# Gated cross-attention and feed-forward: another order of projections and attention units, and other ways for the weights

## What was changed

The first two value products now come ahead of the keys, then three groups of keys. The query weights come in one transfer whose rows are 8 KB long (each partition gets four neighbouring rows of the weights, and the first normalization writes its tile in the matching order); before, they came in two transfers by groups of columns. The reordering of the key weights goes from ScalarE to GpSimd, the spreading of the inverses from VectorE to ScalarE. Short and long units stand in another order, with new lists on every engine for it; the first up products come before the end of the last unit. The warm-up has 12 products instead of 14. The core of the diff:

```diff
-    UNITS = [(0, 0), (0, 1), (1, 0), (0, 2), (1, 1), (0, 3), (1, 2), (1, 3)]
+    UNITS = [(0, 0), (0, 1), (1, 0), (0, 2), (0, 3), (1, 1), (1, 2), (1, 3)]
...
+    TURNS = [("hidden", 0), ("hidden", 1), ("probs", 0, 0), ("probs", 0, 1), ("inverse", 0), ("probs", 1, 0),
+             ("probs", 1, 1), ("probs", 2, 0), ("probs", 2, 1), ("inverse", 1), ("probs", 2, 2), ("probs", 2, 3),
+             ("inverse", 2), ("probs", 3, 0), ("probs", 3, 1), ("probs", 4, 0), ("inverse", 3), ("probs", 4, 1),
+             ("probs", 5, 0), ("inverse", 4), ("probs", 5, 1), ("probs", 5, 2), ("probs", 5, 3), ("inverse", 5),
+             ("probs", 6, 0), ("probs", 6, 1), ("probs", 6, 2), ("probs", 6, 3), ("second", 0), ("probs", 7, 0),
+             ("probs", 7, 1), ("inverse", 6), ("probs", 7, 2), ("probs", 7, 3), ("inverse", 7), ("second", 1)]
+
+    ACT_TURNS = [0, 1, 3, 4, 6, 9, 10, 11, 12, 14, 16, 17, 19, 21, 22, 23, 26, 27, 28, 31, 32, 33, 34, 35]
+    DVE_TURNS = [2, 5, 7, 8, 13, 15, 18, 20, 24, 25, 29, 30]
...
-    WARM_UP = 14
+    WARM_UP = 12
...
+            sp.dma_start(wv[:, :], wkvT[:, D:2 * D]).then_inc(wv_in, 16)
             sp.dma_start(x_res[:, 0, :], x[0:P, :]).then_inc(x_in[0], 16)
-            sp.dma_start(wk_raw, wkvT[:, 0:D]).then_inc(wk_in, 16)
-            sp.dma_start(x_res[:, 1, :], x[P:2 * P, :]).then_inc(x_in[1], 16)
-            sp.dma_start(wv[:, :], wkvT[:, D:2 * D]).then_inc(wv_in, 16)
-            sp.dma_start(wq_raw[:, :, P:D], wqT[:, P:D].rearrange("(k p) o -> p k o", p=P)).then_inc(wq_rest, 16)
+
+            sp.dma_start(wq_raw[:, :, :], wqT.rearrange("(p k) o -> p k o", k=KD)).then_inc(wq_in, 16)
...
             for _ in range(WARM_UP):
                 nc.tensor.matmul(score_banks[0][:, 0, 0:P], ones[:, :], ones[:, :], start=True, stop=True)
             pe.wait_ge(ctx_in, 16)
+            pe.wait_ge(wv_in, 16)
+            project_values(0, products_bank)
+            project_values(1, project_bank)
             pe.wait_ge(wk_ordered, 1)
-            project_keys(0)
+            pe.wait_ge(v_ready, 1)
+            project_keys(0, products_bank)
+            pe.wait_ge(v_ready, 2)
+            project_keys(1, project_bank)
+            pe.wait_ge(k_ready, 1)
+            project_keys(2, products_bank)
             pe.wait_ge(consts_ready, 1)
             turn_hidden(0)
-            project_keys(1)
-            pe.wait_ge(k_ready, 1)
-            project_keys(2)
-            pe.wait_ge(k_ready, 2)
+            turn_hidden(1)
+            pe.wait_ge(k_ready, 3)
+            project_keys(3, products_bank)
+            wait_turned(pe, turn_of("hidden", 0))
             pe.wait_ge(wq_ordered[0], 1)
-            wait_turned(pe, turn_of("hidden", 0))
-            project_queries(0, slice(0, P), products_bank)
-            turn_hidden(1)
+            project_queries(0, slice(0, P), project_bank)
+            wait_turned(pe, turn_of("hidden", 1))
+            pe.wait_ge(k_ready, 4)
+            project_queries(0, slice(P, T), products_bank)
             pe.wait_ge(q_ready, 1)
             unit_scores(0)
-            pe.wait_ge(k_ready, 3)
-            pe.wait_ge(wv_in, 16)
-            project_values(0)
             pe.wait_ge(wq_ordered[1], 1)
-            wait_turned(pe, turn_of("hidden", 1))
-            project_queries(1, slice(0, T), products_bank)
+            project_queries(1, slice(0, T), project_bank)
             turn_probs(0, 0)
             turn_probs(0, 1)
             pe.wait_ge(q_ready, 2)
             unit_scores(1)
-            pe.wait_ge(v_ready, 1)
-            project_queries(0, slice(P, T), project_bank)
+            turn_inverses(0)
...
+            project_out(0, 3)
             turn_inverses(5)
+            pe.wait_ge(att_ready, 5)
             unit_products(5)
             turn_probs(6, 0)
-            turn_probs(6, 1)
-            project_out(0, 3)
-            unit_scores(7)
-            turn_inverses(6)
-            turn_probs(6, 2)
             pe.wait_ge(x2_ready, 1)
             project_out(1, 0)
+            turn_probs(6, 1)
+            unit_scores(7)
+            turn_probs(6, 2)
             turn_probs(6, 3)
             project_out(1, 1)
+            turn_second(0)
             turn_probs(7, 0)
+            pe.wait_ge(att_ready, 6)
+            unit_products(6)
             turn_probs(7, 1)
-            unit_products(6)
-            turn_probs(7, 2)
-            turn_probs(7, 3)
-            project_out(1, 2)
-            turn_inverses(7)
-            unit_products(7)
-            turn_second(0)
-            project_out(1, 3)
-
+            turn_inverses(6)
 
             pe.wait_ge(exp_ready, HEADS * NU)
             wait_pieces(pe, range(GATING))
             wait_turned(pe, turn_of("second", 0))
             up(0)
+            turn_probs(7, 2)
+            turn_probs(7, 3)
+            project_out(1, 2)
+            pe.wait_ge(att_ready, 7)
+            unit_products(7)
+            turn_inverses(7)
             up(1)
+            project_out(1, 3)
+
+            pe.wait_ge(att_ready, 8)
+            down(0)
             up(2)
-
-            pe.wait_ge(att_ready, NU)
-            down(0)
+            down(1)
+            up(3)
+            down(2)
             turn_second(1)
-            up(3)
-            down(1)
+            down(3)
...
-            down(10)
+            down(10, [0])
             down(11)
+            down(10, [1])
             down(12)
...
+            def spread_inverse(n):
+                act.wait_ge(inverse_step, n + 1)
+                if n >= 2:
+                    act.wait_ge(turned_ps, turn_of("inverse", n - 2) + 1)
+                copy(spread[n % 2][:, :].rearrange("p (h d) -> p h d", h=HEADS),
+                     inverses[:, n, :].unsqueeze(2).broadcast_to([P, HEADS, HD]), inverse_ready)
...
-            act.dma_start(wq_raw[:, :, 0:P], wqT[:, 0:P].rearrange("(k p) o -> p k o", p=P)).then_inc(wq_first, 16)
+            act.dma_start(wk_raw, wkvT[:, 0:D]).then_inc(wk_in, 16)
+            act.dma_start(x_res[:, 1, :], x[P:2 * P, :]).then_inc(x_in[1], 16)
             act.dma_start(first_weight[:, :], key_weight[0:1, :].broadcast_to([P, 1])).then_inc(weight_in, 16)
-            act.wait_ge(wk_in, 16)
-            copy(in_order(wk[:, :]), heads_first(wk_raw), wk_ordered)
-            keys_out(0)
+            values_out(0, products_bank)
+            values_out(1, project_bank)
+            keys_out(0, products_bank)
+            keys_out(1, project_bank)
+            keys_out(2, products_bank)
             hidden_out(0)
-            keys_out(1)
-            keys_out(2)
-            queries_out(1, 0, slice(0, P), products_bank)
             hidden_out(1)
-            exponentials(0, [0])
-            values_out(0)
-            exponentials(0, [1, 2, 3])
-            queries_out(2, 1, slice(0, T), products_bank)
-            exponentials(1, [0])
+            keys_out(3, products_bank)
+            queries_out(1, 0, slice(0, P), project_bank)
+            exponentials(0)
+            queries_out(3, 1, slice(0, T), project_bank)
+            queries_out(2, 0, slice(P, T), products_bank)
+            spread_inverse(0)
...
+                hidden, to = x_res[:, tt, :], normed[:, tt, :]
+                if rstd_made is ln1_rstd:
+
+                    hidden, to = hidden.rearrange("p (j k) -> p k j", k=KD), to.rearrange("p (k j) -> p k j", k=KD)
+                nc.vector.tensor_scalar(to, hidden, moments[:, tt, 0:1], rstd[:, tt:tt + 1], ALU.subtract, ALU.mult
+                                        ).then_inc(done, 1)
...
-                dve.wait_ge(inverse_step, n + 1)
-                if n >= 2:
-                    dve.wait_ge(turned_ps, turn_of("inverse", n - 2) + 1)
-                nc.vector.tensor_copy(spread[n % 2][:, :].rearrange("p (h d) -> p h d", h=HEADS),
-                                      inverses[:, n, :].unsqueeze(2).broadcast_to([P, HEADS, HD])
-                                      ).then_inc(inverse_ready, 1)
...
+            dve.wait_ge(wq_in, 16)
+            nc.vector.tensor_copy(in_order(wq[:, :, 0:P]), heads_first(wq_raw[:, :, 0:P])).then_inc(wq_ordered[0], 1)
             dve.wait_ge(masks_ready, 4)
             maxima(0)
             probs_out(0, 0)
+            inverse(0)
             maxima(1)
-            inverse(0)
             probs_out(1, 0)
+            maxima(2)
             inverse(1)
-            maxima(2)
+            quotients(0)
...
+            pool.wait_ge(wk_in, 16)
+            nc.gpsimd.tensor_copy(in_order(wk[:, :].rearrange("p (g f) -> p g f", f=P)),
+                                  heads_first(wk_raw.rearrange("p (g f) -> p g f", f=P))).then_inc(wk_ordered, 1)
+            for tt in range(TT):
+                inverse_deviation(ln1_stats, ln1_rstd, tt)
+            pool.wait_ge(wq_in, 16)
             for g in range(1, GROUPS):
                 f = slice(P * g, P * g + P)
-                nc.gpsimd.tensor_copy(wq[:, :, f].rearrange("p k (h d) -> p k h d", d=HD),
```

(194 more changed lines are left out.)

41 lines of the change are left out of this document (11 added, 30 removed).

## The program it belongs to

```python
x = x + tanh(g_xattn[0]) * xattn(layernorm(x), ctx_512, Wq, Wkv_expand, Wout)
x = x + tanh(g_ffn[0]) * ffn(layernorm(x), w_gating, w_linear)

# xattn: 16 heads of 32, 512 queries and 512 keys, context of width 128
qp = q @ Wq.T
k, v = split(latent_kv @ Wkv_expand.T, 2)
scores = einsum('bhqd,bhkd->bhqk', qh, kh) / sqrt(32)
attn = softmax(where(tril, scores, min))
out = einsum('bhqk,bhkd->bhqd', attn, vh) @ Wout.T

# ffn: 512 -> 2048 -> 512, operands rounded to float8_e4m3
activations = gelu(x @ w_gating[0]) * (x @ w_gating[1])
outputs = activations @ w_linear
```

## The kernel as it stood

| measure | value |
|---|---|
| median of 3 runs | 93.73 us (92.85 to 94.2) |
| the profiled execution, its own time | 93.85 us |
| its span, slowest core (7) | 91.8 us |
| spans of the eight cores | 85.9 to 91.8 us |
| TensorE busy (matmul) | 81.1 us, 88% |
| VectorE busy | 52.4 us, 57% |
| ScalarE busy | 45.6 us, 50% |
| GpSimd busy | 33.3 us, 36% |
| DMA | 16.65 MB, mean 181 GB/s |

### One profiled run, no edit

One profiled execution on the slowest core, in us unless ns is written; L12 is line 12 of the kernel. 1 busy time (PEld: TensorE's weight loads), 2 busy tenths in 40 slices (PEclk: granted clock), 3 DMA queues, 4 the chain that ended last, 5 costly groups with the idle time before them and its releaser, 6 DMA issues.

```text
span 91.8 us, 2006 instructions; the slowest of 8 cores (85.9 to 91.8 us)
## 1 busy us (share of the span) xinstructions
PE 81.1 (88%) x718; PEld 55.6 (61%) x718; DVE 52.4 (57%) x157; ACT 45.6 (50%) x125; POOL 33.3 (36%) x47
## 2 busy tenths in 40 slices
PE   4990399999999999979999999997969999999930
PEld 4990263767874756535657636766748877777510
DVE  0030550063777548695879799866686942444670
ACT  0500434377565969598676818957315330222350
POOL 6303039480070801684447580039099200000000
PEclk9999655899999999999999999999999999999999
DMA  0977998999999999998998998840000000000015
GB/s 11 236 124 256 393 206 145 312 266 223 340 415 285 258 260 293 245 186 229 389 335 285 306 219 270 305 181 21 7 0 0 7 0 0 0 0 7 0 56 180
DMA packets 7610, 16.65 MB, mean 181 GB/s; under 512 B 816, under 2 KB 2352, under 8 KB 7600
## 3 DMA queue, kind: packets, MB, share of 16 engines
q1 hardware_dynamic: 6784, 15.99, 60.9%
q10 hardware_dynamic: 816, 0.52, 2.4%
HBM read 15.99 MB, written 0.52 MB: 180 GB/s over the span
## 4 chain that ended last, share of the span: by engine, by line
PE 73%; DMA 9%; DVE 8%; ACT 2%; issue 2%; POOL 1%; POOLq 1%; SPq 0%; ACTq 0%
PE scores L386 13%; PE turned L336 13%; DMA w_raw<-in_wkvT 9%; PE work L309 8%; PE scores L323 7%; PE work L367 7%; PE work L303 7%; PE work L398 7%; PE work L358 5%; PE work L313 3%; PE turned L293 3%; DVE normed L727 3%; DVE values L858 2%; DVE stats L721 1%; PE turned L344 1%
## 5 line engine op out<-in xcount | busy, mean ns | idle before, releaser
L917 POOL CAST w_fp<-w_raw 128x1024 fp8e4<-128x1024 f32 x24 | 24.6, 1056 | 19.5 <-DMA w_raw<-in_w_gating 17.2
L736 DVE CUSTOM_DVE_ANT_0 scores<-scores,mask 128x256 f32<-128x256 f32 (+1 forms) x32 | 17.0, 582 | 7.2 <-PE scores L323 7.2
L596 ACT ACTIVATE probs<-scores,row_bias 128x256 f32<-128x256 f32 (+1 forms) x32 | 18.4, 588 | 5.3 <-DVE row_bias L736 5.2
L386 PEld LDWEIGHTS scores<-ctx,w_fp 128*128 128x128 fp8e4 x208 | 14.1, 98 | 2.9 <-issue 0.7
L386 PE MATMUL scores<-ctx,w_fp 128*128 128x128 fp8e4 (+1 forms) x208 | 15.6, 231 | 0.0
L336 PEld LDWEIGHTS turned<-ident,probs 128*128 128x128 f32 x96 | 10.6, 140 | 7.1 <-issue 4.9
L336 PE MATMUL turned<-ident,probs 128*128 128x128 f32 x96 | 14.2, 279 | 0.6 <-ACT probs L596 0.6
L627 ACT ACTIVATE wk<-scores 128x256 bf16<-128x256 f32 (+1 forms) x13 | 5.6, 432 | 13.0 <-PE scores L386 13.0
L755 DVE COPY probsT<-turned 128x512 f32<-128x512 f32 x12 | 8.1, 688 | 6.8 <-PE work L358 4.1
L303 PE MATMUL work<-ctx,wk 128*128 128x512 f32 x8 | 6.7, 956 | 3.6 <-ACT wk L570 3.6
L570 ACT ACTIVATE probsT<-turned 128x512 f32<-128x512 f32 x12 | 7.1, 599 | 4.4 <-PE turned L336 4.4
(11 more groups left out here) (53 smaller groups left out, 84.5 us busy)
## 6 DMA issues: line engine op xcount, KB each, us to landing
w_raw<-in_w_gating SPq DMA_DIRECT2D x8, 1024.0 KB, 20.7
w_raw<-in_w_linear SPq DMA_DIRECT2D x4, 1024.0 KB, 21.8
wo<-in_woT SPq DMA_DIRECT2D x1, 1024.0 KB, 22.5
w_raw<-in_wqT SPq DMA_DIRECT2D x1, 768.0 KB, 11.0
x_res<-in_x SPq DMA_DIRECT2D x2, 256.0 KB, 7.4
out_tokens<-values SPq DMA_DIRECT2D x4, 128.0 KB, 1.9
ctx<-in_ctxT ACTq DMA_DIRECT2D x1, 256.0 KB, 5.6
w_raw<-in_wqT ACTq DMA_DIRECT2D x1, 256.0 KB, 9.1
```

The costliest lines, as they stand in the source:

```text
L386: last = nc.tensor.matmul(dst[:, jj, :], up_weight(piece_fp8, i, k, 2 * jp + jj), h2T[:, k, P * tt:P * (tt + tiles)], start=(k == 0), stop ...
L596: nc.scalar.activation(probs[h][:, 0:places(tt)], scores[h][:, 0:places(tt)], ACT.Exp, scale=-1.0, bias=row_bias[:, n, h:h + 1], accum_out ...
L736: nc.vector.tensor_tensor_reduce(bank, bank, masks[tt][:, :], -SCALE, FINITE, ALU.add, ALU.min, row_bias[:, n, h:h + 1]).then_inc(max_read ...
L917: last = nc.gpsimd.tensor_copy(w_fp8[:, c, f], w_raw[:, c, f], saturate=False)
```

## A guess before measuring

TensorE was taken to bound the kernel, with gains only from its waits or low-clock time at the attention's two ends. 2.1 + 1.0 + 1.0 - 0.9 = 3.2 us saved, so 93.7 becomes 90.5 us, range 88.4 to 93.0.

## Measured

New time over old: 1.036, so slower.

The changed kernel is slower. It takes 97.6 us (median of 4, 96.78 to 105.51) against 93.44 us before (median of 4, 92.85 to 94.2); the ratio is 1.036, 95% interval 1.020 to 1.051. The profiled execution took 96.78 us, with a span of 94.7 us on the slowest core, where before it was 91.8. Executions in which one die ran at a lower clock are left out of the ratio: here the one at 105.51 us (the other three have a median of 97.32), and in a later repeat four of five (105.03 to 106.3), whose fifth took 97.25 us.

A forecast was written before the change was run, and what follows sets the result against it.

The forecast's parts named there:

- whole-row query weights: At the start: they carry the same bytes and should arrive before the query products need them; no time charged.
- GpSimd reorders the key weights at ScalarE's price: At the start: GpSimd's reordering of the key weights is taken to cost what ScalarE's pass did.
- Two value products in the hole, 2.1 us: Start: two value products, 1.05 us each, fill TensorE's idle stretch before the keys, taking 2.1 us off the end.
- The clock, 1.0 us back: Start: three keys lose about 2.8 us at the low clock; a shorter idle stretch returns 1.0 us.
- The seam to the feed-forward, 1.0 us of waits saved: Attention's end: TensorE's second-normalization waits, 0.55 and 0.93 us, shrink by 1.0 us through an earlier first tile and overlap.
- The charge of 0.9 us for new waits in the middle: Attention units: projections spent early leave softmax gaps unfilled and busy ScalarE spreads the inverses; 0.9 us lost.
- the worst case named: Eight attention units: TensorE waits 0.7 us on ScalarE in each, 5.6 us, giving 95.2 us; slower by over 2%: 0.07.

## Afterwards

### Why the prediction was wrong

I predicted 90.5 us (88.4 to 93.0), faster; the changed kernel takes 97.6 us.

**The main cause.** The change put two transfers late that the start needs: the second token tile moved to ScalarE's DMA queue, and a 512-byte transfer (the key weight, 128 packets of 4 bytes) went last in that queue. TensorE stands idle ahead of its first score product for the second normalized token tile, 6.58 us in one wait on the slowest core and at least 3.15 us on every core. That tile's normalization follows, in VectorE's list, two mask writes that wait for the 512 bytes. Meanwhile the sync engine's queue moves packets of 8 KB (the query weights), which the token tile meets, and after 13 us of 4 KB, which the small transfer meets. The two queues alternate by packets (178 against 174 between 8 and 13 us, 93 against 90 from 13 to 17), so that each packet of 4 bytes can wait for a long one. The small transfer lands at 18.3 us on the slowest core; before, the mask writes ran at 12.07 us there.

What shows it is a run with the token tile issued on the sync engine's queue, ahead of the query weights, and the rows left at 8 KB: the first scores started at 17.4 us on the median core instead of 22.8. With rows of 2 KB alone they started at 17.6. With the mask writes moved behind the normalization alone, at 20.5, so the place of the mask writes alone does not make the delay; the tile itself is late as well (its statistics start at 11.24 to 12.89 us, before at 7.81 to 11.33). TensorE's new list has a share that no run separates: the fourth key, 1.91 us at the low clock, stands behind the turn of that tile, as do all query products; before, every key and query product that came ahead of the first scores was ahead of the turn as well.

**A second wait right behind it.** With the start mended the kernel still took 97.35 us, since the time is the slowest core's: where weight pieces land late, GpSimd's small operation for the second normalization stood behind their conversion, and TensorE idled 5.3 us in the middle on one core and 3.5 on another, the two slowest. With that operation two pieces earlier as well, the kernel took 91.04 us, 6.2 us less than the 97.25 us of the changed kernel on the same chip. That the two together make the loss is shown by this run. The second mended by itself was not tried, but the changed kernel idles only 0.48 us in that stretch, so by its trace that alone would bring nothing.

**The step that failed.** The prediction gave the transfers no term in its sum. It said of the whole-row query weights that they carry the same bytes and should arrive before the query products need them, and it kept the start of the kernel before, with something put into its hole. They do arrive in time (by about 14.7 us on the slowest core), though the late start helps: with both waits mended, VectorE waited 1.12 us for them on one core. But the prediction asked when they arrive, and not what they do to the other queue, nor in which place the key weight and the second tile now stand. In the place of that missing term the runs showed a start 9.3 us later on the median core (22.8 us against 13.45), of which 5.4 us went with the move of the token tile and 3.45 us are products moved ahead. The diff showed both moves of transfers. That GpSimd reorders the key weights at ScalarE's price was right (1.08 against 1.11 us).

**Two value products in the hole, 2.1 us.** The prediction put the two first value products into TensorE's idle stretch before the keys. They run there, at 5.85 us, but nothing was gained at the start even with both waits mended: the first scores then start at 17.05 us on the median core against 13.45 before, 3.6 us later, for 3.45 us of products moved ahead. The hole of 3.59 us was read from the slowest core, on which the key weights had landed late. Core 0 of the same execution of the kernel before had a hole of 1.71 us and no low clock, and a span of 85.9 us:

```profile
7.85 1.10 PE L303 MATMUL work<-ctx,wk 128*128 128x512 f32 x2 [1.71 <-ACT wk L570]
...
12.72 0.71 PE L323 MATMUL scores<-keys,queries 32*128 32x256 f32 x8
```

What was a row of one core in one execution was taken for a stage of the kernel.

**The clock, 1.0 us back.** The prediction hoped for three keys at the full clock. (It put their loss at 2.8 us; the figure it names, 3.38 us for two keys where one takes 0.86, gives 2.5 for three.) Three keys did run at nearly 1 us each, but in all it went the other way. The new idle stretch lies before the work, as the old one did, and on six of eight cores the granted clock between 18 and 22 us was 0.50 to 0.54; the median core had 0.96 over its whole span, before 0.98.

**The seam to the feed-forward, 1.0 us of waits saved.** Not gained. The turn of the first tile no longer waits, but a wait of 1.04 us for ScalarE's last exponential came in its place, and the second tile costs 0.87 and 0.35 us where it cost 0.93: 2.3 us in all against 1.5 before on the slowest core.

**The charge of 0.9 us for new waits in the middle, and the worst case named, 0.7 us of waiting on ScalarE in each of eight units.** Both too dark. From the first scores to the first up product TensorE waits 0.48 us in all, against 1.1 to 3.6 us before, although ScalarE spreads the inverses and is busy 12.28 of 15 us. The time ended on the slower side, but by another way than the one named.

**What the change is worth with both waits mended.** The changed kernel then took 91.04 us against 92.08 for the kernel before, 0.7% by the ratio, not the 3.4% predicted. The median core has the same span in both, 87.75 and 87.7 us; what differs is the spread, 85.8 to 89.3 us over ten executions against 84.8 to 92.5 over twelve. And the kernel before was not mended: in it GpSimd's small operation stands behind nine pieces, and TensorE waited over 2.5 us for it on two cores. So no run shows that the reordering itself gains anything; the kernel before with that operation moved was not tried.

### What to carry to other kernels

When a diff moves transfers, write down both DMA queues packet by packet, not byte by byte, and look at the smallest transfer and at whoever waits for it in an in-order list. Where a list waits, put all work that is ready ahead of the wait. A tiny operation, on a queue or on an engine, should not stand behind bulk work that waits for memory when a busier engine needs it. With a metric that is the slowest core's, look at several cores before pricing a wait: a hole on one core is not a stage, and mending a wait on the median core may leave the time where it was.

### What was not expected of the hardware

- A transfer of 512 bytes, in 128 packets, made the two behind it in its queue land 5.0 and 3.9 us later on one core when put first (2.5 to 5.9 and 0.4 to 5.1 us over all cores), and itself took 10.6 to 16.1 us to land when put last.
- VectorE slows beside GpSimd's copies: the same normalization took 0.73 us on core 6 when GpSimd was idle and 1.47 us when it was reordering query weights (with the mask writes moved behind the normalization), the copy of 128x512 elements 0.62 and 1.54 us. The "GPSIMD Engine Reference" of the Trainium skill, section "Specifications", says that the two engines share their interfaces to SBUF and contend when VectorE is in a two-port mode or reads two inputs from SBUF. The trace agrees in the direction, and gives a factor of 2 to 2.5 here; which mode VectorE was in, it does not show.
- The cores are fed unequally. In one execution of the kernel with the token tile ahead of the query weights, GpSimd had converted the eighth piece at 42.9 us on core 2 and at 55.7 us on core 5. The lists decide whether that costs anything: it cost core 5 5.3 us, and nothing in the run with both waits mended.
